# A sorted-edge message sum by counting matrices: four edge tiles share 39 columns of counts, in rounds of three gathered and three counted chunks

## The chip, the cores and the metric

The kernel runs on one core of a Trainium2 chip. The metric is the device time of one execution in microseconds; the number before the change is the median of three runs. Engines: TensorE (PE, with its weight loads as PEld), VectorE (DVE), ScalarE (ACT), GpSimd (POOL) and SyncE (SP, which only issues transfers here).

## The reference

Four graph layers run one after the other on 6250 nodes of 128 features and 100,000 edges sorted by destination. Each takes `h = max(layernorm(x), 0)` and adds its result to x: an attention layer, a four-head softmax layer, a filter layer over edge attributes, and a plain message sum followed by a two-layer perceptron. The change concerns the last, and the set-up of the third:

```python
agg = jax.ops.segment_sum(x[src], dst, num_segments=x.shape[0])
h = (1.0 + EPS) * x + agg
h = jnp.maximum(h @ W1 + b1, 0.0)
return h @ W2 + b2
```

So the last edge pass has to add, for each edge, the 128 features of its source node to the column of its destination node.

## The kernel before

Edges lie in tiles of 128 and chunks of C = 8 tiles: T = 784 tiles, 98 chunks; the last tiles are padding. Nodes are padded to 6656 (52 blocks of 128). Because edges are sorted by destination, a tile touches only a few neighbouring destination columns; `setup_phase` computes each tile's first destination (`base_i`), each edge's place behind it (`place_f`), and `narrow_i`, which is 1 when no tile spans more than 16 columns. `both_paths` (L839) reads that flag on each engine and takes the narrow path, or a general one that walks 52 windows over all chunks. The narrow path is what runs.

`mixed_sum_edges` (L1347) sums the messages in two ways at once. A *gathered* chunk has its 1024 source rows fetched from the table in memory by GpSimd, one indirect transfer for each tile, and TensorE multiplies each tile's rows by a one-hot of the places (`sums`, L1607; the one-hot is `make`, L1528); Vector adds the 128-column result to the accumulator `acc` (`add`, L1535). A *counted* chunk fetches nothing. For each of its tiles Vector makes two one-hots (`hots`, L1521): `low_hot`, which source row within a block of 128, and `key_hot`, which block and which of 16 places (52 x 16 = 832 columns). Their product on TensorE (`build`, L1619, two halves of 416 columns into two PSUM banks) is the count matrix of the tile. Scalar copies it to bf16 in SBUF (L1473). For a whole round TensorE then multiplies the node table, held in SBUF in three bf16 parts, by the counts: 3 x 52 products of 16 tiles x 16 columns = 256 columns (`multiply`, L1628), and Vector adds each tile's 16 columns to `acc` (`windows_of`, L1545).

A round is five chunks, three gathered and two counted (`ROUND, GATHERED = 5, 3`): 19 rounds, and three chunks over that are gathered. The products of a round run during the next round, a share of them behind each `build`. Which instruction follows which is written out by hand: Vector's and TensorE's `body` put `make`, `add`, `windows_of` and `sums` at fixed tile numbers t of the round. GpSimd runs up to two rounds ahead: six buffers of rows, each freed by `add`, and within a chunk its pairs of transfers wait for marks of the semaphore `counted` (`gather_behind`). Scalar copies counts two tiles behind; Vector makes one-hots up to four tiles ahead (`HOTS = 4`).

At the start SP loads the node table into the SBUF place of the second count buffer (L1400), after Vector has read the column numbers that GpSimd wrote there. In round 0 Scalar rounds it to bf16 in four slabs for each of three parts (`split`, L1455) and Vector subtracts each part from the rest (`leave`, L1515), between the one-hots and count copies of that round. Ahead of round 0 Vector computes `low` and `key` for all edges in eight full-width operations (L1506 to L1513). After the last round come its products, the left-over chunks, the windows of the last round, and the perceptron stage.

The pass before, `filter_edges` (L1667), begins with weights from memory and small Vector operations (L1940 to L1960); then GpSimd gathers, TensorE multiplies, Scalar and Vector work chunk by chunk. Vector's first operation on a chunk is `first_filter` (L1965).

## Time and profile before

| | us |
|---|---|
| median of 3 runs | 4212.73 (4206.16 to 4213.3) |
| the profiled execution's own time | 4209.2 |
| its span, first to last instruction | 4206.8 |
| PE busy | 3638.6 (86%) |
| PEld busy | 3000.7 (71%) |
| DVE busy | 2146.0 (51%) |
| ACT busy | 1406.1 (33%) |
| POOL busy | 2780.8 (66%) |
| granted TensorE clock, mean over the span | 0.688 |

A view in order of time gives start, length, engine, line, operation, output<-input, shape and count; in brackets stands the idle time of that engine before it and what ended it. Rows of the same kind that follow each other are merged: the length then runs from the first start to the last end, and a matmul's end lies some 0.17 us behind the start of the next one, because matmuls are pipelined; what a matmul costs in a stream is read from start to start. The table by stage gives for each stretch its length, then busy time and number of instructions of PE, PEld, DVE, ACT and POOL, the granted clock, the share of the DMA engines and GB/s. GpSimd's busy time leaves out the issue time between its instructions. The granted clock is a share of 2.4 GHz; the two levels seen are 1.0 and 0.5.

### The profile page before, as it was taken

The numbers are of one execution on the slowest core, as the hardware profiler recorded it, in microseconds if no ns is written. First come the engines' busy times: TensorE is split into PE (matmuls) and PEld (weight loads), VectorE is DVE, ScalarE is ACT, GpSimd is POOL, SyncE is SP. The second block draws the span as 40 slices with busy tenths as digits, with TensorE's granted clock in tenths as the row PEclk, the third lists the DMA queues.
The fourth block names the chain that finished last, engine by engine and source line by source line (L and its number), as shares of the span: only waits on it lengthen the run. The fifth ranks groups of instructions, "written<-read, shape, count | busy, mean of one in ns | idle before, by whom it ended". The sixth has DMA issues, their size and how long they took to land. (4 is left out here: it accounts for less than half of the span.)

```text
span 4206.8 us, 77142 instructions
## 1 busy us (share of the span) xinstructions
PE 3638.6 (86%) x20694; PEld 3000.7 (71%) x20695; DVE 2146.0 (51%) x6675; ACT 1406.1 (33%) x1987; POOL 2780.8 (66%) x2916
## 2 busy tenths in 40 slices
PE   3749999998579999999997868898888875999997
PEld 1539999998448888888887846565655553777776
DVE  4864444444555555555556744454544445444442
ACT  2310000000241111111114756666667654444442
POOL 4767777777347777777751047777777765777772
PEclk9755555555675555555557987778778776999998
DMA  4742222222463333232323153333333322111112
GB/s 146 241 125 54 54 54 54 54 54 54 118 235 80 80 78 80 78 80 77 80 60 99 45 150 101 106 109 104 106 104 109 108 76 68 52 52 51 51 51 53
DMA packets 259340, 371.46 MB, mean 88 GB/s; under 512 B 53950, under 2 KB 180469, under 8 KB 258933
## 3 DMA queue, kind: packets, MB, share of 16 engines
q0 software_dynamic: 90624, 185.78, 17.1%
q1 hardware_dynamic: 161001, 176.11, 13.8%
q10 hardware_dynamic: 7440, 6.55, 0.5%
q8 instruction: 94, 1.54, 0.2%
q14 instruction: 181, 1.48, 0.1%
HBM read 322.48 MB, written 45.75 MB: 88 GB/s over the span
## 5 line engine op out<-in xcount | busy, mean ns | idle before, releaser
L922 POOL DMA_INDIRECT m_rows<-table,e_idx x1048 | 1004.5, 959 | 329.6 <-issue 290.7
L922 POOL DMA_INDIRECT m_hT<-table,e_idx x560 | 529.9, 946 | 169.6 <-issue 146.6
L922 POOL DMA_INDIRECT e_rows<-table,e_idx x480 | 462.4, 963 | 144.7 <-issue 139.6
L1305 PE MATMUL e_agg<-e_weights,m_ones 128*128 128x32 f32 x1568 | 481.6, 401 | 0.0
L1305 PEld LDWEIGHTS e_agg<-e_weights,m_ones 128*128 128x128 f32 x1568 | 428.3, 333 | 0.0
L922 POOL DMA_INDIRECT m_more<-table,e_idx x336 | 318.4, 948 | 102.0 <-issue 85.6
L1631 PE MATMUL e_out<-e_counts,e_nodes 128*128 128x256 bf16 x2964 | 382.6, 279 | 0.0
L2195 PE MATMUL e_x<-e_key,e_rows_T 128*128 x1568 | 373.9, 420 | 2.5 <-DMA e_key<-key_dram 2.5
L1473 ACT ACTIVATE e_counts<-e_count 128x832 bf16<-128x832 f32 x304 | 262.4, 864 | 318.6 <-PE e_count L1624 318.6
L2195 PEld LDWEIGHTS e_x<-e_key,e_rows_T 128*128 128x128 f32 x1568 | 352.3, 330 | 9.7 <-issue 7.3
L1782 PE MATMUL e_z<-e_edge,e_w 128*128 128x512 f32 x392 | 256.4, 789 | 113.0 <-DVEq L1967 96.8
L1631 PEld LDWEIGHTS e_out<-e_counts,e_nodes 128*128 128x128 bf16 x2964 | 297.3, 100 | 79.6 <-issue 6.3
L1793 PEld LDWEIGHTS e_z<-e_w,e_filt 128*128 128x128 f32 x1568 | 244.3, 245 | 51.5 <-issue 51.5
L1304 PE MATMUL e_agg<-e_weights,m_more 128*128 128x16 f32 x896 | 264.3, 375 | 14.6 <-DVEq L1273 9.5
L1793 PE MATMUL e_z<-e_w,e_filt 128*128 128x128 f32 x1568 | 267.7, 341 | 0.0
L1304 PEld LDWEIGHTS e_agg<-e_weights,m_more 128*128 128x128 f32 x896 | 242.2, 330 | 33.5 <-issue 33.5
L1230 ACT ACTIVATE e_pl<-e_diff 128x8 f32<-128x8 f32 x98 | 20.6, 210 | 734.3 <-DVE e_diff L1264 734.3
L2156 ACT ACTIVATE e_p<-e_p 128x32 f32<-128x32 f32 x98 | 22.5, 229 | 684.6 <-DVEq L2324 684.6
L1804 PE MATMUL e_agg<-e_onehot,e_message 128*128 128x16 f32 x1568 | 235.2, 294 | 8.9 <-DVE e_message L1979 8.9
L1804 PEld LDWEIGHTS e_agg<-e_onehot,e_message 128*128 128x128 f32 x1568 | 225.3, 229 | 17.3 <-issue 9.2
L2219 PEld LDWEIGHTS e_agg<-e_weights,m_hT 128*128 128x128 f32 x928 | 199.0, 326 | 41.6 <-issue 41.6
L1782 PEld LDWEIGHTS e_z<-e_edge,e_w 128*128 128x128 f32 x392 | 85.9, 243 | 192.0 <-issue 89.7
(349 smaller groups left out, 6936.6 us busy)
## 6 DMA issues: line engine op xcount, KB each, us to landing
e_edge<-edge_T SPq DMA_DIRECT2D x98, 512.0 KB
lu_place<-lo_dram SPq DMA_DIRECT2D x49, 512.0 KB, 4.5
e_key<-key_dram SPq DMA_DIRECT2D x98, 256.0 KB
m_rows<-table,e_idx POOLq DMA_INDIRECT x1088, 2.5
key_dram<-key_out SPq DMA_DIRECT2D x13, 1024.0 KB, 4.7
m_hT<-table,e_idx POOLq DMA_INDIRECT x608, 2.5
e_rows<-table,e_idx POOLq DMA_INDIRECT x528, 2.6
table<-m_rows SPq DMA_DIRECT2D x26, 256.0 KB, 2.3
```

What stands on the lines that cost most here:

```text
L922: pool.indirect_dma_start(rows[:, t, :], None, table, bass.IndirectOffsetOnAxis(ap=idx[:, t:t + 1], axis=0)).then_inc(landed[t * len(lande ...
L1230: act.activation(pl[b][:, :, 0], diff[:], ACT.Exp).then_inc(p_ready, 1)
L1304: pe.matmul(to[:, 0, cols], s.rows[at.r][:, t, :], both[:, t, 0, :], start=False, stop=False)
L1305: ins = pe.matmul(to[:, 1:3, cols], m.ones[:], both[:, t, :, :], start=False, stop=(t == C - 1))
L1473: act.activation(counts[at.b][:, :, t * W_NARROW:(t + 1) * W_NARROW].rearrange("p (h n) w -> p h n w", h=2), count_ps[t % 2][:, :, 0:PART] ...
L1631: ins = pe.matmul(out_ps[b][:, 0:L * W_NARROW], nodes[:, part, block_no, :], counts[b][:, block_no, :], start=(i == 0), stop=(i == 3 * NB ...
L1782: ins = pe.matmul(z1[:, cols], w1[:], edge[at.b][:, cols], start=True, stop=True)
L1793: ins = pe.matmul(z2[at.b][:, cols], filt1[at.b][:, cols], w2[:], start=False, stop=(t % G4 == G4 - 1))
L1804: ins = pe.matmul(agg[at.b][:, ds(rel[t], W)], message[at.b][:, t * P:(t + 1) * P], s.onehot[at.b][:, t * W:(t + 1) * W], start=False, sto ...
L2156: act.activation(p[:], p[:], ACT.Exp).then_inc(p_ready, 1)
L2195: ins = pe.matmul(to[:, q * HEADS * W:(q + 1) * HEADS * W], rows_T[:, t, :], key[at.b][:, :, ds(rel[t], W)], start=True, stop=True)
L2219: ins = pe.matmul(to[:, :, ds(rel[t], W)], s.rows[at.r][:, t, :], part[:, q * HEADS * W:(q + 1) * HEADS * W], start=False, stop=(t == C - 1))
```

## The change

Rounds become six chunks, three gathered and three counted: 16 rounds and two chunks over. The four counted tiles of half a chunk (a *share*) now use one window of 39 destination columns that begins at the first tile's base. Within it tile i has a fixed place, `SHARE_FIRST` 0, 5, 12, 18 with widths 12, 18, 18, 21, so tiles overlap and their counts add up in PSUM. The count matrix of a share, 49 x 39 columns, is spread over four PSUM banks of 12 or 13 blocks. For each bank TensorE first multiplies a row of zeros into columns 12 to 39 of every block, which opens the bank, and then adds four products, one for each tile of the share. Scalar copies one bank for each step. A round has 6 shares, so `multiply` has 6 x 39 = 234 columns, over 49 blocks (the padding blocks go). Vector makes the four low one-hots of a share in one operation and adds six windows of 39 columns a round in place of sixteen of 16.

The keys are computed earlier: `plan_counts` runs on Vector in the set-up of `filter_edges`, with each tile's first and last destination loaded again, and also works out the flag `fits_i`, which takes the place of `narrow_i` in the last pass. The node table is loaded without waiting for the column numbers, 49 blocks of it, in two parts. Slabs are 15, 15, 14 and 5 blocks. The fixed places of `make`, `add`, `windows_of` and `sums` in the round are moved to match 24 steps.

```diff
-ROUND, GATHERED = 5, 3
+ROUND, GATHERED = 6, 3
+SHARE = 4
+SHARE_COLS = 39
+SHARE_FIRST, SHARE_WIDTH = (0, 5, 12, 18), (12, 18, 18, 21)
...
-def both_paths(eng, m, path):
-
-    narrow = eng.value_load(m.narrow_i[:], min_val=0, max_val=1)
+def both_paths(eng, m, path, flag=None):
+
+    narrow = eng.value_load((m.narrow_i if flag is None else flag)[:], min_val=0, max_val=1)
...
+def plan_counts(v, k, m, planned, tile_first, tile_last, plan, fit):
+
+    T = rounds_of(k)[0] * ROUND * C
+    assert T * P <= k.E
+    ch = Chain(v, planned)
+    of_share = lambda t: t[:, 0:T].rearrange("p (g i) -> p g i", i=SHARE)
+    first, last = plan[0][:], plan[1][:]
+    ch.add(v.tensor_copy(first, tile_first[:]))
+    ch.step(v.tensor_copy(last, tile_last[:]))
+    begins = of_share(first)[:, :, 0:1].to_broadcast([P, T // SHARE, SHARE])
+    ch.step(v.tensor_tensor(of_share(last), of_share(last), begins, ALU.subtract))
+    at = tile_first[:].bitcast(F32)
+    ch.step(v.tensor_tensor(of_share(at), of_share(first), begins, ALU.subtract))
+    for i in range(SHARE):
+        part = of_share(last)[:, :, i]
+        ch.add(v.tensor_scalar(part, part, float(1 - SHARE_FIRST[i] - SHARE_WIDTH[i]), None, ALU.add))
+        part = of_share(at)[:, :, i]
+        ch.add(v.tensor_scalar(part, part, -float(SHARE_FIRST[i]), None, ALU.add))
+    ch.wait()
+    ch.add(v.tensor_reduce(fit[:, 0:1], last[:, 0:T], AX.X, ALU.max))
+    ch.step(v.tensor_reduce(fit[:, 1:2], at[:, 0:T], AX.X, ALU.min))
+    ch.add(v.tensor_scalar(fit[:, 0:1], fit[:, 0:1], 0.0, None, ALU.is_le))
+    ch.step(v.tensor_scalar(fit[:, 1:2], fit[:, 1:2], 0.0, None, ALU.is_ge))
+    ch.add(v.tensor_copy(fit[0:1, 3:4], m.narrow_i[:]))
+    ch.step(v.tensor_tensor(fit[:, 2:3], fit[:, 0:1], fit[:, 1:2], ALU.mult))
+    ch.step(v.tensor_tensor(fit[0:1, 2:3], fit[0:1, 2:3], fit[0:1, 3:4], ALU.mult))
+    ch.add(v.tensor_copy(m.fits_i[:], fit[0:1, 2:3]))
+
+    whole_no, valid = tile_last[:], plan[1][:]
+    ch.step(v.tensor_scalar(whole_no, m.src_idx[:], P - 1, None, ALU.bitwise_and))
+    ch.step(v.tensor_copy(m.low[:], whole_no))
+    ch.step(v.tensor_scalar(whole_no, m.src_idx[:], 7, None, ALU.logical_shift_right))
+    ch.step(v.tensor_copy(m.key[:], whole_no))
+    for i in range(SHARE):
+        part = of_share(m.key[:])[:, :, i]
+        ch.add(v.scalar_tensor_tensor(part, part, float(SHARE_WIDTH[i]), of_share(at)[:, :, i], ALU.mult, ALU.add))
+    ch.step(v.tensor_scalar(valid, m.place_f[:], float(W_NARROW), None, ALU.is_lt))
+    ch.step(v.tensor_tensor(m.key[:, 0:T], m.key[:, 0:T], m.place_f[:, 0:T], ALU.add))
+    ch.step(v.scalar_tensor_tensor(m.key[:], m.key[:], 1.0, valid, ALU.add, ALU.mult))
+    ch.step(v.tensor_scalar(m.key[:], m.key[:], -1.0, None, ALU.add))
...
-    NB, NC = k.NB, k.NC
-    COLS = NB * W_NARROW
-    PART = COLS // 2
-    L = 2 * C
-    HOTS = 4
+    NB = -(-k.N // P)
     GATHER = GATHERED
+    L = (ROUND - GATHER) * C
+    SHARES = L // SHARE
+    SUMS = SHARES * SHARE_COLS
+    COLS = NB * max(SHARE_WIDTH)
+    HOTS = 2 * SHARE
+    banks = [NB * n // SHARE for n in range(SHARE + 1)]
     rounds, rest = rounds_of(k)
-    slab = [NB * n // 4 for n in range(5)]
+    CUT = 44
+    slab = [0, 15, 30, CUT, NB]
     shares = [NB * 3 * n // (L - 1) for n in range(L)]
+    assert max(banks[n + 1] - banks[n] for n in range(SHARE)) * SHARE_COLS <= 512 and CUT * 2 * P <= NB * SUMS
...
-        whole = counts[1][:].rearrange("p n w -> p (n w)").bitcast(F32).rearrange("p (n d) -> p n d", d=P)
-        low, key = sb("low", [P, k.T], F32), sb("key", [P, k.T], F32)
-        whole_no = counts[0][:].rearrange("p n w -> p (n w)").bitcast(I32)[:, 0:k.T]
-        valid = counts[0][:].rearrange("p n w -> p (n w)").bitcast(F32)[:, k.T:2 * k.T]
+        whole_head = counts[1][:].rearrange("p n w -> p (n w)")[:, 0:CUT * 2 * P].bitcast(F32).rearrange("p (n d) -> p n d", d=P)
+        whole_tail = sb("whole_tail", [P, NB - CUT, P], F32)
+        whole = lambda q: whole_head[:, slab[q]:slab[q + 1], :] if q < 3 else whole_tail[:]
         number = sb("number", [P, COLS], F16)
-        number_i = counts[1][:].rearrange("p n w -> p (n w)").bitcast(I32)[:, 0:COLS]
+        number_i = counts[0][:].rearrange("p n w -> p (n w)").bitcast(I32)[:, 0:COLS]
         number_b = sb("number_b", [P, P], BF16)
-        low_hot = [sb(f"low_hot{n}", [P, P], BF16) for n in range(HOTS)]
-        key_hot = [sb(f"key_hot{n}", [P, COLS], BF16) for n in range(HOTS)]
+        low_hot = [sb(f"low_hot{n}", [P, SHARE, P], BF16) for n in range(HOTS // SHARE)]
+        key_hot = [sb(f"key_hot{n}", [P, NB * SHARE_WIDTH[n % SHARE]], BF16) for n in range(HOTS)]
...
-        count_ps = [ps(f"count{n}", [P, 2, 512]) for n in range(2)]
+        count_ps = [ps(f"count{n}", [P, 512]) for n in range(SHARE)]
...
-                sp.wait_ge(number_ready, 2)
-                sp.dma_start(whole, table.rearrange("(n p) d -> p n d", p=P)).then_inc(whole_loaded, 16)
-                sp.wait_ge(whole_loaded, 16)
+                blocks = table.rearrange("(n p) d -> p n d", p=P)
+                sp.dma_start(whole_head, blocks[:, 0:CUT, :]).then_inc(whole_loaded, 16)
+                sp.dma_start(whole_tail[:], blocks[:, CUT:NB, :]).then_inc(whole_loaded, 16)
+                sp.wait_ge(whole_loaded, 32)
...
-                            steps_of = ((10, 12, 13), (16, 17, 18), (21, 23, 24))[j]
+                            steps_of = ((12, 14, 16), (20, 22, 24), (28, 30, 32))[j]
                             gather_behind(pool, slots[r], idx[at.b][:, j * C:(j + 1) * C], s.gathered[r], table, s.idx_seen,
-                                          [(counted, at.n * L + (t + 3 - 2 * L)) for t in steps_of])
+                                          [(counted, at.n * L + (t + 1 + SHARE - 2 * L)) for t in steps_of])
...
-                            act.wait_ge(counted, at.n * L + t + 3)
-                            act.activation(counts[at.b][:, :, t * W_NARROW:(t + 1) * W_NARROW].rearrange("p (h n) w -> p h n w", h=2),
-                                           count_ps[t % 2][:, :, 0:PART].rearrange("p h (n w) -> p h n w", w=W_NARROW),
-                                           ACT.Copy).then_inc(count_free, 1)
+                            share, bank = t // SHARE, t % SHARE
+                            blocks = slice(banks[bank], banks[bank + 1])
+                            act.wait_ge(counted, at.n * L + (t + 1 + SHARE))
+                            place = count_ps[bank][:, 0:(banks[bank + 1] - banks[bank]) * SHARE_COLS]
+                            act.activation(counts[at.b][:, blocks, share * SHARE_COLS:(share + 1) * SHARE_COLS],
+                                           place.rearrange("p (n w) -> p n w", w=SHARE_COLS), ACT.Copy).then_inc(count_free, 1)
...
                     def hots(at, t):
                         tile = at.n * (ROUND * C) + GATHER * C + t
-                        v.wait_ge(counted, 1 if at.static and at.n * L + t < HOTS - 2 else at.n * L + t + 3 - HOTS)
+                        if t % SHARE == 0 and not (at.static and at.n == 0 and t == 0):
+                            v.wait_ge(counted, at.n * L + t)
                         q = t % HOTS
-                        v.tensor_scalar(low_hot[q][:], number_b[:], low[:, ds(tile, 1)], None, ALU.is_equal).then_inc(hot_ready, 1)
-                        v.tensor_scalar(key_hot[q][:], number[:], key[:, ds(tile, 1)], None, ALU.is_equal).then_inc(hot_ready, 1)
+                        if t % SHARE == 0:
+                            v.tensor_tensor(low_hot[q // SHARE][:], number_b[:].unsqueeze(1).to_broadcast([P, SHARE, P]),
+                                            m.low[:, ds(tile, SHARE)].unsqueeze(2).to_broadcast([P, SHARE, P]), ALU.is_equal).then_inc(hot_ready, 1)
+                        v.tensor_scalar(key_hot[q][:], number[:, 0:NB * SHARE_WIDTH[q % SHARE]], m.key[:, ds(tile, 1)], None,
+                                        ALU.is_equal).then_inc(hot_ready, 1)
...
-                        for t, base in enumerate(bases_of(v, nc, k, m.base_i, chunk, None)):
-                            window = acc[:, ds(base, W_NARROW)]
-                            count = n * L + half * C + t
-                            cols = slice((half * C + t) * W_NARROW, (half * C + t + 1) * W_NARROW)
-                            v.wait_ge(window_added, count + L + L)
-                            v.tensor_tensor(window, window, out_ps[b][:, cols], ALU.add).then_inc(window_added, 1)
+                        for i in range(half * SHARES // 2, (half + 1) * SHARES // 2):
+                            base = v.value_load(m.base_i[0:1, ds((n * ROUND + GATHER) * C + i * SHARE, 1)], min_val=0, max_val=k.N - 1)
+                            window = acc[:, ds(base, SHARE_COLS)]
+                            v.wait_ge(window_added, n * SHARES + (i + 2 * SHARES))
+                            v.tensor_tensor(window, window, out_ps[b][:, i * SHARE_COLS:(i + 1) * SHARE_COLS], ALU.add).then_inc(window_added, 1)
...
-                            if t == 4 and not second:
+                            if t == 7 and not second:
                                 add(n - 1, 1 - b, 1 - b, 2)
-                            if t in (5, 12) and not third:
-                                windows_of(n - 2, b, 0 if t == 5 else 1)
-                            if t == 6:
+                            if t in (9, 18) and not third:
+                                windows_of(n - 2, b, 0 if t == 9 else 1)
+                            if t == 10:
                                 make(n, 1 - b, 1)
-                            if t == 9:
+                            if t == 15:
                                 add(n, b, b, 0)
-                            if t == 11:
+                            if t == 17:
                                 make(n, b, 2)
-                            if t == 14:
+                            if t == 23:
...
                     def build(at, t):
-                        q, count = t % HOTS, at.n * L + t
-                        pe.wait_ge(hot_ready, 2 * count + 2)
-                        pe.wait_ge(count_free, count + 1)
-                        for half in range(2):
-                            ins = pe.matmul(count_ps[t % 2][:, half, 0:PART], low_hot[q][:], key_hot[q][:, half * PART:(half + 1) * PART],
-                                            start=True, stop=True)
+                        share, bank = t // SHARE, t % SHARE
+                        first, last = banks[bank], banks[bank + 1]
+                        if bank == 0:
+                            pe.wait_ge(hot_ready, (SHARE + 1) * SHARES * at.n + (SHARE + 1) * (share + 1))
+                        pe.wait_ge(count_free, at.n * L + (t + 1))
+                        place = count_ps[bank][:, 0:(last - first) * SHARE_COLS].rearrange("p (n w) -> p n w", w=SHARE_COLS)
+                        rest_cols = SHARE_COLS - SHARE_WIDTH[0]
+                        pe.matmul(place[:, :, SHARE_WIDTH[0]:], m.zeros[:],
+                                  m.zeros[:, 0:rest_cols].unsqueeze(1).to_broadcast([1, last - first, rest_cols]), start=True, stop=False)
+                        for i in range(SHARE):
+                            q, width = share * SHARE % HOTS + i, SHARE_WIDTH[i]
+                            ins = pe.matmul(place[:, :, SHARE_FIRST[i]:SHARE_FIRST[i] + width], low_hot[q // SHARE][:, i, :],
+                                            key_hot[q][:, first * width:last * width].rearrange("p (n w) -> p n w", w=width),
+                                            start=False, stop=(i == SHARE - 1))
...
+                sp.dma_start(tile_first[:], k.dram["dst_first"].partition_broadcast(P)).then_inc(tiles_loaded, 16)
+                sp.dma_start(tile_last[:], k.dram["dst_last"].partition_broadcast(P)).then_inc(tiles_loaded, 16)
...
+                v.wait_ge(tiles_loaded, 32)
+                plan_counts(v, k, m, planned, tile_first, tile_last, plan, fit)
```

## Rows read from the trace of the kernel before

**Rows 1.** Table by stage: filter pass, rounds of the last pass.

```profile
2443.00:3485.00 1042.00, 867.33 (x4006) 601.08 (x4006) 509.40 (x838) 665.70 (x705) 762.88 (x796) 0.77 0.37 105
3543.00:4110.00 567.00, 547.07 (x4322) 442.90 (x4323) 237.38 (x951) 249.22 (x289) 422.69 (x457) 0.95 0.20 51
```

**Rows 2.** GpSimd in order of time, last pass; then the line of its copies.

```profile
3811.10 0.94 POOL L922 DMA_INDIRECT e_rows<-table,e_idx  x1 [0.30 <-issue]
3812.34 0.94 POOL L922 DMA_INDIRECT e_rows<-table,e_idx  x1 [0.30 <-issue]
...
L1430 POOL COPY e_idx<-m_src_idx x18: 207/218/445, 3575.4 to 4103.8; 128x24 int32 x16, 128x24 int32<-128x24 int32 x2
```

**Rows 3.** Order of time, TensorE, last pass, two stretches.

```profile
3811.74 1.25 PE L1631 MATMUL e_out<-e_counts,e_nodes 128*128 128x256 bf16 x10
3812.83 0.51 PE L1624 MATMUL e_count<-e_key_hot,e_low_hot 128*128 128x416 bf16 x2
3813.18 1.36 PE L1631 MATMUL e_out<-e_counts,e_nodes 128*128 128x256 bf16 x11
...
3815.11 1.95 PE L1615 MATMUL e_agg<-e_place_hot,e_rows 128*128 128x16 f32 x16 [0.40 <-DMA e_rows<-table,e_idx]
...
3817.44 2.34 PE L1631 MATMUL e_out<-e_counts,e_nodes 128*128 128x256 bf16 x10
...
3826.46 0.23 PE L872 MATMUL e_agg<-m_zeros 1*128 1x128 bf16 x1
...
3828.42 0.51 PE L1624 MATMUL e_count<-e_key_hot,e_low_hot 128*128 128x416 bf16 x2
```

**Rows 4.** Table of waits, 3560 to 4100 us: in total, times, longest.

```profile
PE e_agg L1615 <- DMA m_rows<-table,e_idx: 14.7, 18, 2.4
```

**Rows 5.** Order of time, TensorE, look-up stage.

```profile
152.01 1.40 PE L613 MATMUL lu_ps<-m_as_part,lu_onehot 128*128 128x52 bf16 x48 [0.90 <-DVE lu_onehot L582]
153.41 0.52 PE L606 MATMUL lu_away<-lu_away_of,lu_hi_T 17*128 17x416 bf16 x2
```

**Rows 6.** Order of time, Vector, last pass.

```profile
3802.37 0.24 DVE L1525 TENSOR_SCALAR e_low_hot<-e_number_b,e_low 128x128 bf16<-128x128 bf16 x1
3802.53 0.42 DVE L1526 TENSOR_SCALAR e_key_hot<-e_number,e_key 128x832 bf16<-128x832 f16 x1
3802.87 0.41 DVE L1525 TENSOR_SCALAR e_low_hot<-e_number_b,e_low 128x128 bf16<-128x128 bf16 x1
...
3810.14 2.30 DVE L1553 TENSOR_TENSOR m_hT<-m_hT,e_out 128x16 f32 x8 [0.36 <-issue]
```

**Rows 7.** Order of time, start of the last pass, all engines.

```profile
3493.50 0.75 SPq L1400 DMA_DIRECT2D e_counts<-table  x1
...
3510.13 1.59 ACT L1460 ACTIVATE e_nodes<-e_counts 128x1664 bf16<-128x1664 f32 x1 [26.15 <-DMA e_counts<-table]
...
3511.75 1.89 DVE L1519 TENSOR_TENSOR e_counts<-e_counts,e_nodes 128x1664 f32<-128x1664 f32 x1 [9.95 <-ACT e_nodes L1460]
...
3514.77 2.00 POOL L888 DMA_INDIRECT m_rows<-table,m_src_idx  x1 [0.30 <-issue]
...
3543.03 0.85 PE L1624 MATMUL e_count<-e_key_hot,e_low_hot 128*128 128x416 bf16 x2 [0.35 <-DVE e_key_hot L1526]
```

**Rows 8.** Order of time, end of the last pass.

```profile
4109.77 17.19 PE L1631 MATMUL e_out<-e_counts,e_nodes 128*128 128x256 bf16 x156
...
4138.20 3.59 PE L1615 MATMUL e_agg<-e_place_hot,e_rows 128*128 128x16 f32 x16 [4.97 <-DMA e_rows<-table,e_idx]
...
4148.91 0.81 SPq L2889 DMA_DIRECT2D o_w<-W  x2
```

**Rows 9.** Order of time, Vector: set-up of the filter pass, then the key chain.

```profile
2467.76 1.28 DVE L1965 SCALAR_TENSOR_TENSOR e_filt<-e_z,e_neg_b,e_low 128x1024 f32<-128x1024 f32 x1 [10.90 <-ACT e_low L1872]
...
3496.64 0.98 DVE L1510 SCALAR_TENSOR_TENSOR e_key<-e_key,m_place_f 128x784 f32<-128x784 f32 x1
3497.65 0.57 DVE L1511 TENSOR_SCALAR e_counts<-m_place_f 128x784 f32<-128x784 f32 x1
```

More of the change, by code:

```diff
@@ L1447, in narrow @@
                                      s.gathered[r - 1] if j else None)
-                both_paths(pool, m, lambda wide: gather_by_window(pool, k, m, s, table) if wide else narrow())
+                both_paths(pool, m, lambda wide: gather_by_window(pool, k, m, s, table) if wide else narrow(), m.fits_i)
             @block.scalar
@@ L1452, in narrow @@
                 def narrow():
-                    act.wait_ge(whole_loaded, 16)
+                    act.wait_ge(whole_loaded, 32)
                     def split(n):
@@ L1460, in split @@
                         act.activation(nodes[:, part, rows, :].rearrange("p n d -> p (n d)"),
-                                       whole[:, rows, :].rearrange("p n d -> p (n d)"), ACT.Copy).then_inc(part_ready, 1)
+                                       whole(q).rearrange("p n d -> p (n d)"), ACT.Copy).then_inc(part_ready, 1)
                     def body(at):
@@ L1500, in add @@
                         v.sem_inc(s.rows_free[at.r], 1)
[L1501 removed]
+                    v.wait_ge(whole_loaded, 32)
                     over_chunks_lagged(v, k, True, make, add, lambda w: next_window(v, m, windows, w))
                 def narrow():
[L1505 to L1513 removed]
                     def leave(n):
@@ L1587, in narrow @@
                         windows_of(rounds - 1, 1 - b, half)
-                    v.wait_ge(window_added, (rounds + 2) * L)
-                both_paths(v, m, lambda wide: wide_path() if wide else narrow())
+                    v.wait_ge(window_added, (rounds + 2) * SHARES)
+                both_paths(v, m, lambda wide: wide_path() if wide else narrow(), m.fits_i)
             @block.tensor
@@ L1630, in multiply @@
                             part, block_no = i // NB, i % NB
-                            ins = pe.matmul(out_ps[b][:, 0:L * W_NARROW], nodes[:, part, block_no, :], counts[b][:, block_no, :],
+                            ins = pe.matmul(out_ps[b][:, 0:SUMS], nodes[:, part, block_no, :], counts[b][:, block_no, :],
                                             start=(i == 0), stop=(i == 3 * NB - 1))
@@ L1652, in body @@
                                 multiply(n - 1, 1 - b, shares[t - 1], shares[t])
-                            if t in (5, 10):
-                                sums(n, at.half, b, 0 if t == 5 else 1)
-                    pe.sem_inc(counted, 2)
-                    pe.sem_inc(count_free, 2)
+                            if t in (8, 16):
+                                sums(n, at.half, b, 0 if t == 8 else 1)
+                    pe.sem_inc(counted, SHARE)
+                    pe.sem_inc(count_free, SHARE)
                     over_rounds(pe, k, body)
@@ L1701, in filter_edges @@
         consts, start, windows = sem("consts"), sem("start"), sem("windows")
+        tiles_loaded, planned = sem("tiles_loaded"), sem("planned")
+        tile_first, tile_last = sb("tile_first", [P, k.T], I32), sb("tile_last", [P, k.T], I32)
+        plan = [sb(f"plan{n}", [P, k.T], F32) for n in range(2)]
+        fit = sb("fit", [P, 4], F32)
         edge_ready = [sem(f"edge_ready{b}") for b in range(2)]
@@ L3028, in build @@
         nodes(whole, 3)
+        m.low, m.key = sbuf(whole, "low", [P, k.T], BF16), sbuf(whole, "key", [P, k.T])
+        m.fits_i = sbuf(whole, "fits_i", [1, 1], I32)
         filter_edges(nc, k, m, m.hT, k.table[3])
```

32 lines of the change are left out of this document (11 added, 21 removed).

## The prediction

> **What bounds the kernel now.** I read the stage table first, because the change lies in the last edge pass (3491 to 4149 us) and in the set-up of the pass before it. In the last pass TensorE is busy 547 of 567 us, but GpSimd, shown busy 423 us with 457 instructions, stands at its own limit too, because the issue time ahead of each is not counted [rows 1]. Its order of time shows it: gathers of 0.94 us start 1.25 us apart, and the 18 index copies, one a round, span 528.4 us, 31.1 us a round; 24 x 1.25 + one copy of about 1 us is 31 [rows 2]. TensorE's own round is shorter, by its start-to-start times at full clock [rows 3]: a product of 256 columns 0.109 us (10 in 1.09), a pair of counting products of 416 columns 0.35 us, the eight sums of a gathered chunk with their opening product 1.96 us (with the two waits ahead of it 2.05). So 156 x 0.109 + 16 x 0.35 + 3 x 2.05 = 17.0 + 5.6 + 6.2 = 28.8 us. The other 2.3 us are waits for gathered rows (14.7 us in 18 waits on one group of buffers) [rows 4] and stretches at the lower of the two clock levels (1.2 GHz), where ten products show 2.34 us instead of 1.25; the one in these rows comes right behind a sum that had waited 0.40 us [rows 3]. The granted clock averages 0.95 of 2.4 GHz [rows 1]. GpSimd sets the round, TensorE is 7% below it.
>
> **Rounds after the change.** T is 784 tiles in 98 chunks. Before: 19 rounds of 3 + 2 chunks and 3 chunks over; after: 16 rounds of 3 + 3 and 2 over. GpSimd's round stays 24 gathers, 31.1 us, but there are three rounds fewer. What TensorE's round becomes:
>
> *Products.* The blocks fall from 52 to 49 and the columns from 256 to 6 x 39 = 234: 147 products of 234/2.4 + 2.4 ns (what 109 ns leaves over 256/2.4) = 0.100 us, 14.7 us.
>
> *Counting.* Each tile fills a bank: one opening product of 27 columns a block, then four of 12, 18, 18 and 21, over 12 or 13 blocks: 1176 columns a tile in five products, where it was 832 in two. Nothing in the trace has just this shape. The lower bound is the column count, 1176/2.4 + 5 x 2.4 = 502 ns, 12.0 us a round. For short products with new weights each, the look-up stage has the nearest row: 48 products of 52 columns with 48 weight loads take 1.40 us, 29 ns each, so weights are loaded behind products far shorter than these [rows 5]. The upper bound is one such 29 ns more for each of the 120 products: 15.5 us. I take 12.0, because the 29 ns hold load and product together.
>
> The output is now cut into pieces of 12 to 27 columns that stand 39 apart. The look-up stage's pair of 416 columns writes 52-column pieces into places of more columns and takes 0.52 us [rows 5], the present counting pair writes one piece and takes 0.51 [rows 3]: cutting cost 2% there. Pieces with odd starts and odd widths no row shows; I add nothing, and price the other case as rival (b). The Trainium skill (Advanced Engine Details and Errata, PSUM Cachelines) says that any non-contiguous pattern slows matmuls significantly and wants every two consecutive elements adjacent. The row of the even pieces speaks against its first half; by the rule the time would be that of rival (b).
>
> *Sums.* Three chunks as before, 6.2 us. Together 14.7 + 12.0 + 6.2 = 32.9 us. To this I add 0.9 us for waits and low clock, under half of today's 2.3 (bounds 0 and 2.3): GpSimd needs 31.1 us of 33.8, so rows land ahead, and I assume that low stretches get fewer with the waits. Forecast round: 33.8 us, TensorE the bound.
>
> *Vector and Scalar in the round.* TensorE now waits for four tiles' one-hots at once, Vector for the share two back. Without sums a share lasts TensorE 4 x 0.50 + 25 x 0.10 = 4.5 us. Vector's work for one share: four key one-hots at 0.34 us (832 columns, start to start; the mean width is 845) and one low one-hot, 512 elements in place of 4 x 128. A 128-element one takes 0.16 us of pitch; at 1.13 ns an element, the rate of the subtraction in rows 7, it is 0.6 us [rows 6, 7]: 2.0 us. Into two of three such shares go three windows at 0.29 us each (eight in 2.30) plus a register load each, which I put at 0.3, and a place one-hot of 0.3: 4.1 us [rows 6]. That fits by 0.4 us. Where a sum's result is awaited in front of the last one-hot, TensorE's share lasts 6.6 us and Vector is done 3.7 us in. Scalar's copy shrinks from 832 to 478 elements, 0.46 us at the 0.96 ns an element of its splits [rows 7], with 1.4 us a tile to do it. So both are covered; if the register loads cost twice as much, 0.5 us comes out twice a round, 15 us in all.
>
> **Start of the pass.** Now: load of the node table 3493.5 to 3510.1, then twelve splits and subtractions of 1.6 and 1.9 us side by side with round 0, whose end shows in the first counting pair of round 1 at 3543.0 [rows 7]. The key chain on Vector goes (it ran under the load, so nothing is saved); the load starts without waiting for the number cast and leaves out 3 of 52 blocks, so it lands at about 3507.5. The subtractions total 3 x 49 x 128 x 1.13 ns = 21 us instead of 23. But round 0 has 24 tiles, and Vector and Scalar now meet only once a share: Scalar's next split waits for a copy that waits for four one-hots, two of which stand behind subtractions. Placed one behind the other by these rows, the last subtraction ends at 3549; then twelve countings at the lower clock (about 1.0 us each) and one sum (3.6) remain: round 0 ends at 3565, between 3556 (higher clock early) and 3572. That is 22 us later than now, for 8 tiles more.
>
> **End of the pass.** Now the last products end at 4127.0, the third left-over chunk waits 4.97 us for its rows, and the pass ends at 4148.9 [rows 8]. After: two left-over chunks, gathered long before, 6.5 us as the first two take now; then six windows instead of sixteen, 4 us: 10.5 us instead of 21.9.
>
> **The plan moved forward.** The set-up of the filter pass gets two loads of the tile bounds and some 32 Vector operations between 2456.9 and the first filter. Full-width ones cost 0.98 us with two tensors and 0.6 with one, the quarter-width ones about 0.25 (estimated from the 0.6): 2 x 0.6 + 2 x 1.0 + 8 x 0.25 + two reductions of 0.9 + eight small ones of 0.15 + (4 x 0.6 + 4 x 0.25 + 2 x 0.6 + 2 x 1.0) = 14.8 us. Vector waits there 10.9 us for Scalar anyway [rows 9], so the first filter slips 4 us; uncovered it would be 15. The filter pass itself is held by gathers (796 GpSimd instructions at 1.25 us are 995 of its 1042 us [rows 1, 2]), and these do not wait for the first filter; ends 0 and +15, I take +2.
>
> **Sum.** 3565 + 15 x 33.8 (507) + last sum and products (2.1 + 14.7) + 10.5 = 4099.3 against 4148.9 now: -49.6; with +2, -47.6. The profiled execution took 4209.2 us (span 4206.8 and 2.4 around it): 4161.6. It lay 3.5 us under the median of the runs, 4212.7, so 4165 for the median.
>
> **Rivals.** (a) A neighbour becomes the bound. GpSimd: during the start-up subtractions, which read two tensors from SBUF, gathers took 2.00 us instead of 0.94 [rows 2, 7]; the six low one-hots of a round become such operations (3.6 us), at full price 31.1 + 3.6 = 34.7. Vector at dearer register loads: 34.8. Both, or the low clock as often as now (+1.1 us): up to 36.4, 4165 + 15 x 2.6 = 4204. Against it: today's three place one-hots a round are of that kind, and the steady gathers take 0.94.
> (b) Slower: the cut, odd output costs. It acts on 24 x 1176 columns a round; the gain is gone when the round reaches 37.0 us (47.6/15 = 3.2 more), 27% on the 12.0 us of counting. At half rate it is +12 us a round, +180: 4345. For it: odd starts are new; against it: 2% in the row above, and today's 16-column sums start at any column without a visible spread. Near no change lies the case that key one-hots of 882 and 1029 columns lose the rate that 832 has: at 1.13 ns a share takes 4.0 us, 6.1 with windows, 1.6 over in two shares a round, +48: 4213.
> (c) More gain: full clock throughout and no stall, 32.9 us, round 0 ending at 3556: 4165 - 13.5 - 9 = 4142.
> (d) The flag says no and the general path runs: 52 windows over all chunks, tens of milliseconds. I worked the bounds out from the reference's inputs: all 192 shares of four tiles fit, each bound with a column to spare. 1%.
>
> **How the numbers follow.** Forecast (round 33.0 to 35.3): 60%, 4153 to 4187. (a) beyond that, 4187 to 4204: 14%. (c): 9%. (b) and (d): 17%, of which 12% end slower and 5% near nothing. Range 4140 to 4204, a good 8 in 10. A measurement of this kernel tells no more than 0.2% (8 us) from no change: faster 0.83, same 0.05, slower 0.12.
>
> **What would show it.** Index copies 33 to 35 us apart instead of 31.1 and no wait of sums for rows: TensorE is the bound. The five counting products of a tile 0.50 us from start to start; 0.6 or more is (b). Round 1 starting near 3565; the pass ending 10 us after its last product; the first filter near 2471. Waits of counting for key one-hots are Vector's part of (a). A round above 37 us makes the forecast wrong.

## The result: 2.2% slower, TensorE's round at 43.0 us

After the change the kernel takes 4304.6 us (4302.3 to 4307.2) beside 4212.4 (4206.2 to 4213.3) before: ratio 1.022, 95% interval 1.020 to 1.024. The forecast was 4165 us, in a range of 4140 to 4204; the prediction was wrong by 140 us, and in sign.

The table by stage of the kernel after (stretch, us, busy time of PE, PEld, DVE, ACT and POOL with instructions, granted clock, DMA share, GB/s), filter pass and rounds of the last pass, as [rows 1] of before:

```profile
2443.00:3485.00 1042.00, 868.35 (x3998) 600.43 (x3998) 522.19 (x869) 663.58 (x701) 765.40 (x795) 0.77 0.37 106
3575.00:4214.00 639.00, 639.00 (x4743) 462.80 (x4743) 230.25 (x614) 207.16 (x358) 343.76 (x365) 0.89 0.14 37
```

The filter pass is what it was. In the rounds the profile shows TensorE busy without a break, and its granted clock has fallen from 0.95 to 0.89. The index copies (minimum, median, maximum in ns; first and last start) and the waits from 3600 to 4215 us (engine, instruction, what it waited for; us in all, times, longest), for [rows 2, 4]:

```profile
L1479 POOL COPY e_idx<-m_src_idx x15: 202/208/220, 3572.6 to 4147.1; 128x24 int32 x12, 128x24 int32<-128x24 int32 x2, 128x16 int32<-128x16 int32 x1
```

```profile
ACT e_counts L1525 <- PE e_count L1675: 414.5, 346, 3.5
DVE e_low_hot L1569 <- PE e_count L1675: 237.7, 85, 5.2
...
POOL m_rows L925 <- PE e_count L1675: 80.5, 24, 5.2
```

The copies stand 41.0 us apart in the mean, the first two 32, as GpSimd starts two rounds ahead, and 39 to 45 after that. ScalarE, VectorE and GpSimd all wait for TensorE's counts, and no sum waits for rows any more: TensorE is the bound, as forecast. Its rounds last 43.0 us: the first opening of round 1 starts at 3569.65, the products behind the last round and one sum of 2.0 us at 4216.62 (both rows below), and (4216.62 - 2.0 - 3569.65)/15 = 43.0. What its round costs shows in its order of time, for [rows 3]: start, us, engine, line, operation, tile, count. First a stretch at full clock, with the weight loads of the same stretch behind it, then one at the lower level.

```profile
3857.38 0.32 PE L1671 MATMUL e_count<-m_zeros 1*128 1x324 bf16 x1
3857.62 0.55 PE L1675 MATMUL e_count<-e_key_hot,e_low_hot 128*128 128x144 bf16 x4
3858.01 0.77 PE L1683 MATMUL e_out<-e_counts,e_nodes 128*128 128x234 bf16 x6
3858.72 0.33 PE L1671 MATMUL e_count<-m_zeros 1*128 1x351 bf16 x1
3858.98 0.58 PE L1675 MATMUL e_count<-e_key_hot,e_low_hot 128*128 128x156 bf16 x4
```

```profile
3857.37 0.09 PEld L1671 LDWEIGHTS e_count<-m_zeros 1*128 1x128 bf16 x1 [0.19 <-ACT e_counts L1525]
3857.62 0.28 PEld L1675 LDWEIGHTS e_count<-e_key_hot,e_low_hot 128*128 128x128 bf16 x4 [0.16 <-issue]
3857.90 0.62 PEld L1683 LDWEIGHTS e_out<-e_counts,e_nodes 128*128 128x128 bf16 x6
```

```profile
3816.64 0.23 PE L875 MATMUL e_agg<-m_zeros 1*128 1x128 bf16 x1
3816.80 1.97 PE L1659 MATMUL e_agg<-e_place_hot,m_rows 128*128 128x16 f32 x16
3818.70 0.46 PE L1671 MATMUL e_count<-m_zeros 1*128 1x324 bf16 x1
3819.09 0.91 PE L1675 MATMUL e_count<-e_key_hot,e_low_hot 128*128 128x144 bf16 x4
3819.79 1.38 PE L1683 MATMUL e_out<-e_counts,e_nodes 128*128 128x234 bf16 x6
```

At full clock six products last 0.71 us to the next opening (3858.01 to 3858.72), seven 0.81: 0.10 us each, as forecast, and 0.11 us over. The opening takes 0.25 us to the first counting product (0.24 and 0.26 in these rows), for 324/2.4 = 0.135 us of columns. The loads say where the rest goes: that of the zeros starts only when the opening starts, 0.19 us after the load before it, and the next one again waits 0.16 us, though other loads lie under products. The ScalarE copy in the bracket, which frees the bank, isn't the reason: the same wait stands ahead of the openings in the first experiment, and there the gap is gone. So an opening costs 0.11 + 0.25 = 0.36 us where 0.14 was entered. The four counting products take 0.39 us instead of 0.36. A tile is 0.75 us, not 0.50; a round 24 x 0.75 + 14.7 + 6.2 = 38.9 us at full clock. The other 4.1 us of the 43.0 are the lower clock: 30 stretches between 3575 and 4215 us in which six products take up to 1.4 us (11 such stretches in the rounds of before). The one above follows a sum that had waited for nothing.

Start and end of the pass, all engines, for [rows 7 to 9]:

```profile
2470.19 1.28 DVE L2025 SCALAR_TENSOR_TENSOR e_filt<-e_z,e_neg_b,e_low 128x1024 f32<-128x1024 f32 x1 [0.80 <-DVE m_key L1389]
...
3495.62 0.75 SPq L1448 DMA_DIRECT2D e_counts<-table  x1
...
3569.65 0.46 PE L1671 MATMUL e_count<-m_zeros 1*128 1x324 bf16 x1
...
4216.62 15.12 PE L1683 MATMUL e_out<-e_counts,e_nodes 128*128 128x234 bf16 x147
...
4243.71 0.20 DVE L1597 TENSOR_TENSOR m_hT<-m_hT,e_out 128x39 f32 x1 [0.56 <-DVE m_hT L1597]
...
4244.79 0.91 SPq L2949 DMA_DIRECT2D o_w<-W  x2
```

The first filter starts 2.4 us later than before, the load of the node table 2.1; round 1 opens at 3569.65 and the last products end at 4231.7.

### The profile page after: what moved, and what is told of

It reads as the page before. It is cut to its first block and busy times, and to the rows that moved or that the text cites. A ratio compares the mean times of both kernels' runs of the same rounds, so it can differ in the third digit from the quotient of the medians.

```text
span 4301.7 us, 76953 instructions
## 1 busy us (share of the span) xinstructions
PE 3750.2 (87%) x21224; PEld 3030.9 (70%) x21225; DVE 2153.4 (50%) x6343; ACT 1364.9 (32%) x2067; POOL 2713.3 (63%) x2833
## 5 line engine op out<-in xcount | busy, mean ns | idle before, releaser
L925 POOL DMA_INDIRECT m_rows<-table,e_idx x992 | 953.4, 961 | 405.1 <-issue 283.0
L925 POOL DMA_INDIRECT e_rows<-table,e_idx x464 | 450.9, 972 | 181.1 <-issue 135.4
L1525 ACT ACTIVATE e_counts<-e_count 128x468 bf16<-128x468 f32 (+1 forms) x384 | 222.2, 579 | 468.7 <-PE e_count L1675 468.7
L1683 PE MATMUL e_out<-e_counts,e_nodes 128*128 128x234 bf16 x2352 | 329.3, 283 | 0.0
L1683 PEld LDWEIGHTS e_out<-e_counts,e_nodes 128*128 128x128 bf16 x2352 | 251.1, 107 | 28.3
L1307 PEld LDWEIGHTS e_agg<-e_weights,m_more 128*128 128x128 f32 x896 | 242.2, 330 | 33.9 <-issue 33.9
L1675 PE MATMUL e_count<-e_key_hot,e_low_hot 128*128 128x216 bf16 (+5 forms) x1536 | 245.4, 292 | 0.0
```

The lines of the kernel that those rows point to most:

```text
L925: pool.indirect_dma_start(rows[:, t, :], None, table, bass.IndirectOffsetOnAxis(ap=idx[:, t:t + 1], axis=0)).then_inc(landed[t * len(lande ...
L1307: pe.matmul(to[:, 0, cols], s.rows[at.r][:, t, :], both[:, t, 0, :], start=False, stop=False)
L1525: act.activation(counts[at.b][:, blocks, share * SHARE_COLS:(share + 1) * SHARE_COLS], place.rearrange("p (n w) -> p n w", w=SHARE_COLS), ...
L1675: ins = pe.matmul(place[:, :, SHARE_FIRST[i]:SHARE_FIRST[i] + width], low_hot[q // SHARE][:, i, :], key_hot[q][:, first * width:last * wid ...
L1683: ins = pe.matmul(out_ps[b][:, 0:SUMS], nodes[:, part, block_no, :], counts[b][:, block_no, :], start=(i == 0), stop=(i == 3 * NB - 1))
```

## Experiments

One theory and two rivals stood at the start: that the openings pay because their weights fill one of 128 rows; that they pay by their columns; that whatever comes first into a bank pays. A "low stretch" below is a run of groups of products at about twice their full-clock time, counted in the order of time. A kernel's time that is first given without a range is that of one execution.

**Openings of 128 rows of zeros.** Same columns, same places (in the diffs from here on, `...` marks a cut, and numbers stand where the code has their names):

```diff
-  pe.matmul(place[:, :, 12:], m.zeros[:],  m.zeros[:, 0:27] ... to_broadcast([1, blocks, 27]), start=True, stop=False)
+  pe.matmul(place[:, :, 12:], zero_rows[:], zero_rows[:, 0:27] ... to_broadcast([P, blocks, 27]), start=True, stop=False)
```

> The changed kernel, with the opening product reading 128 rows of zeros as weights and as moving data, in place of one row; same 324 or 351 columns, same places. Theory: it is the one-row weights that cost 0.11 us ahead of an opening and 0.11 us behind it, because neither their load nor the next one runs under a product. Then the opening takes 0.14 to 0.15 us to the first counting product instead of 0.25, the gap ahead of it goes, 24 x 0.215 = 5.2 us a round less: 43.0 -> 37.8 us, 4226 us in all, lower still if the stretches at the lower clock get fewer. Rival 1, the opening is slow by its columns (a moving operand that repeats one piece, an output in cut pieces): no change, 4296 to 4313. Rival 2, whatever product comes first into a bank that ScalarE has just read pays: no change, 4296 to 4313.

4166 us. Of a repeat, for an interval, I expected:

> The changed kernel with 128-row openings once more, unchanged, for an interval: 4160 to 4172 us, 0.8 to 1.2% under the kernel before.

4160.4 us (4155.5 to 4164.5), ratio to before 0.989 (0.987 to 0.990). Order of time of TensorE and the row of the rounds (columns as above), first run:

```profile
3802.09 0.77 PE L1685 MATMUL e_out<-e_counts,e_nodes 128*128 128x234 bf16 x6
3802.70 0.31 PE L1673 MATMUL e_count<-e_zero_rows 128*128 128x324 bf16 x1
3802.84 0.54 PE L1677 MATMUL e_count<-e_key_hot,e_low_hot 128*128 128x144 bf16 x4
```

```profile
3575.00:4080.00 505.00, 505.00 (x4737) 459.24 (x4736) 231.71 (x612) 206.71 (x357) 356.39 (x370) 1.00 0.19 47
```

The gap ahead is gone (six products 0.61 us), the opening takes 0.14 us, a round 33.9 us (clearing product of one sum to that three later, 3808.09 to 3841.98). The other half came unasked: the granted clock is 1.00, with no low stretch at all. I had expected 4226 us with the low clock as it was; the further 60 us go with the clock. Nothing but the rows of zeros differs (of the weights and of the moving data, which share them), so these make both prices, and both rivals, which expected no change, fall.

**One row, fewer columns.** Only columns 12 to 17 are opened, which neither tile 0 nor tile 3 holds; tiles in the order 0, 3, 1, 2:

```diff
-  pe.matmul(place[:, :, 12:], m.zeros[:], ... [1, blocks, 27] ...)
-  for i in range(SHARE):
+  pe.matmul(place[:, :, 12:18], m.zeros[:], ... [1, blocks, 6] ...)
+  for i in (0, 3, 1, 2):
```

> The changed kernel with the opening still of one row but only 6 columns a block wide (columns 12 to 17, which neither tile 0 nor tile 3 holds), tiles in the order 0, 3, 1, 2: 72 or 78 columns instead of 324 or 351. Theory (a fixed price of one-row weights): only the columns go, 252/2.4 = 0.105 us a tile, 2.5 us a round: 40.5 us, 4267 us, and from an opening to the first counting product 0.14 us at full clock, for 0.03 us of columns. Rival 1 (price by the column): 0.248 x 21/27 = 0.193 us a tile, 4.6 us a round, 4235 us. Rival 2: 4267.

```profile
3802.63 0.77 PE L1683 MATMUL e_out<-e_counts,e_nodes 128*128 128x234 bf16 x6
3803.34 0.21 PE L1671 MATMUL e_count<-m_zeros 1*128 1x72 bf16 x1
3803.48 0.55 PE L1675 MATMUL e_count<-e_key_hot,e_low_hot 128*128 128x144 bf16 x4
```

4219 us, nearer to the rival's 4235 than to 4267. The rows decide otherwise: the opening still takes 0.14 us for 0.03 us of columns, and the gap stays (six products 0.71 us). What made the time fall further is the clock, 0.97, with 9 low stretches in place of 30; rounds without one last 36.2 us (clearing product to that three later), as 24 x (0.11 + 0.14 + 0.39) + 14.7 + 6.2 = 36.3 says.

**32 and 64 rows.**

> The changed kernel with openings of 32 rows of zeros (weights and moving data), 324 or 351 columns. Where the fixed price belongs to any weights that fill less than the array: gap of 0.11 us ahead and 0.25 us to the first counting product stay, 38.9 us a round at full clock, 4235 us without low stretches, 4305 with as many as with one row (30 between 3575 and 4215 us). Where only a single row pays: as with 128 rows, 4166 us.

> The same with 64 rows. Where anything under 128 rows pays: 38.9 us a round at full clock, 4235 to 4305 us by the low stretches. Where it doesn't: 4166 us.

4280 and 4276 us. The opening with 32 rows, in order of time:

```profile
3854.27 0.77 PE L1685 MATMUL e_out<-e_counts,e_nodes 128*128 128x234 bf16 x6
3854.98 0.32 PE L1673 MATMUL e_count<-e_zero_rows 32*128 32x324 bf16 x1
3855.23 0.55 PE L1677 MATMUL e_count<-e_key_hot,e_low_hot 128*128 128x144 bf16 x4
```

The same 0.11 us ahead and 0.25 us for the opening, with 64 rows too. The low stretches are 21 and 20, the granted clock 0.94 in both. So it isn't the single row: weights of 1, 32 and 64 rows pay the same fixed price, those of 128 none. Rows between 64 and 128 were not run.

**Two openings in a row.** Banks 0 and 1 of a share are opened together ahead of bank 0's products, then 2 and 3; one row as in the change.

```diff
-  pe.wait_ge(count_free, at.n * L + (t + 1))
-  pe.matmul(... bank ..., start=True, stop=False)
+  if bank % 2 == 0:
+      pe.wait_ge(count_free, at.n * L + (t + 2))
+      for o in (bank, bank + 1): pe.matmul(... o ..., start=True, stop=False)
```

> The changed kernel with the same one-row openings of 324 or 351 columns, but two banks opened one behind the other ahead of the first bank's counting products, none ahead of the second's. If the price lies in going from 128-row weights to one-row weights and back, a pair pays it once: about 0.22 us for every second tile less, 12 x 0.22 = 2.6 us a round, 4265 us, or less with fewer low stretches; the second opening of a pair starts about 0.14 us behind the first. If every one-row product pays for itself: no change, 4296 to 4313 us.

```profile
3853.45 0.78 PE L1687 MATMUL e_out<-e_counts,e_nodes 128*128 128x234 bf16 x6
3854.06 0.57 PE L1679 MATMUL e_count<-e_key_hot,e_low_hot 128*128 128x156 bf16 x4
3854.47 0.88 PE L1687 MATMUL e_out<-e_counts,e_nodes 128*128 128x234 bf16 x7
3855.28 0.46 PE L1675 MATMUL e_count<-m_zeros 1*128 1x324 bf16 x2
3855.67 0.55 PE L1679 MATMUL e_count<-e_key_hot,e_low_hot 128*128 128x144 bf16 x4
```

4241 us. A pair takes 0.39 us for 0.27 us of columns: 0.12 us over, once; the gap of 0.11 us stands ahead of the pair only, and six products ahead of a tile without opening take 0.61 us. The price is that of going from 128-row weights to fewer and back, not of each such product. There are 18 low stretches, and the clock is 0.93.

**The kernel before with an opening added.** Ahead of each counting pair, which still starts its bank, one product of 324 columns: of one row, then of 128.

```diff
+  pe.matmul(count_ps[t % 2][:, 0, 0:324], m.zeros[:], m.zeros[:, 0:27] ... to_broadcast([1, 12, 27]), start=True, stop=True)
   for half in range(2):
```

> The kernel before, with a one-row opening product of 324 columns put ahead of each pair of counting products (the pair still starts the bank, so nothing else changes): the suspected cost by itself. Theory: 16 x (0.11 + 0.25) = 5.7 us more of TensorE a round, 28.8 -> 34.5, with today's waits and low clock 36.8 at most: 3.4 to 5.7 us above GpSimd's 31.1 in 19 rounds, 4277 to 4320 us. Rival 1: 4.0 us more, 32.8 to 35.1 us a round, 4245 to 4290. Rival 2: the pair is first into its bank already, the opening adds its 0.145 us of columns, 2.3 us a round, TensorE at 31.1: 4212 to 4256.

> The kernel before with an opening of 128 rows of zeros and 324 columns ahead of each pair, where the run with one row took 4322 us. Theory (the rows make the price, not the extra product): 16 x 0.145 = 2.3 us more of TensorE a round, 28.8 -> 31.1, level with GpSimd's 31.1; with none to 2.3 us of waits and low clock 4212 to 4256 us, and no more low stretches than the 11 of the kernel before. Rival (one more product ahead of a bank's first brings the gaps and the clock down, whatever its rows): about 4320.

```profile
3806.95 1.25 PE L1633 MATMUL e_out<-e_counts,e_nodes 128*128 128x256 bf16 x10
3808.13 0.31 PE L1623 MATMUL e_count<-m_zeros 1*128 1x324 bf16 x1
3808.38 0.52 PE L1626 MATMUL e_count<-e_key_hot,e_low_hot 128*128 128x416 bf16 x2
```

```profile
3804.55 1.36 PE L1636 MATMUL e_out<-e_counts,e_nodes 128*128 128x256 bf16 x11
3805.75 0.31 PE L1626 MATMUL e_count<-e_zero_rows 128*128 128x324 bf16 x1
3805.89 0.51 PE L1629 MATMUL e_count<-e_key_hot,e_low_hot 128*128 128x416 bf16 x2
```

4322 us with one row (first fence), 2 us over the range I expected: ten products last 1.18 us to the opening instead of 1.09, the opening 0.25. With the 34 low stretches, clock 0.91, a round takes 37.5 us (its index copies at 3838.3 and, eight rounds on, 4138.6), 0.7 over the upper end of what I expected. With 128 rows (second fence) 4209 us beside 4205 for the kernel before, clock 1.00 and no low stretch from 3560 to 4110 us; GpSimd's 31.1 us a round have room for the 16 extra products there.

**Unbroken output.** With 128-row openings, every product writes one piece from the bank's start:

> The changed kernel with 128-row openings, every product of a bank now writing one unbroken piece from the bank's start (the four tiles' counts then lie on top of each other, so the sums it makes are not the reference's); the opening covers all 468 or 507 columns. With the pieces, four counting products take 0.378 us for 828 columns, 33 ns over 828/2.4 = 345. If the cut output makes that surplus: 0.355; if not: 0.378. The wider opening adds 0.06 us a tile either way, 1.4 us a round: 4166 + 21 less 8 = 4179 us, or 4187.

```profile
3856.48 0.36 PE L1672 MATMUL e_count<-e_zero_rows 128*128 128x468 bf16 x1
3856.68 0.52 PE L1676 MATMUL e_count<-e_key_hot,e_low_hot 128*128 128x144 bf16 x4
3857.03 0.77 PE L1684 MATMUL e_out<-e_counts,e_nodes 128*128 128x234 bf16 x6
```

The four products take 0.35 us; cut in pieces, 0.37 to 0.38 (4175 us in all, with the wider opening). So cutting the output costs about 0.02 us in 0.375, 6%, 0.5 us a round: there, but far from the 27% of rival (b). The Trainium skill (Advanced Engine Details and Errata, PSUM Cachelines) has non-contiguous patterns slow matmuls significantly; measured here it is these 6%.

**No opening at all.** Tile 0 is made 18 columns wide and starts the bank; tile 3 fills the rest of it, columns 18 to 38; tiles 1 and 2 only add:

```diff
-SHARE_FIRST, SHARE_WIDTH = (0, 5, 12, 18), (12, 18, 18, 21)
+SHARE_FIRST, SHARE_WIDTH = (0, 5, 12, 18), (18, 18, 18, 21)
...
-  pe.matmul(place[:, :, 12:], m.zeros[:], ..., start=True, stop=False)
-  for i in range(SHARE):
+  for i in (0, 3, 1, 2):
...
-      start=False, stop=(i == SHARE - 1))
+      start=(i == 0), stop=(i == 2))
```

> The changed kernel without opening products: tile 0 is made 18 columns wide and starts the bank, then tile 3 (columns 18 to 38, the rest of the bank), then tiles 1 and 2, which only add. 900 columns a bank in four products instead of 1152 in five. Theory (one-row weights): counting takes 900/2.4 + 4 x 10 ns = 0.415 us a tile instead of 0.75 with its gap, 24 x 0.335 = 8.0 us a round less: 43.0 -> 35.0 us at the present clock, 4184 us; where the low stretches go too, TensorE needs 31 us and GpSimd's 31.1 us bounds the round: 4130 to 4140 us. Rival 1 (the opening's columns are slow): its 0.248 us goes, 0.03 comes, the 0.11 us gap stays: 37.8 us, 4226. Rival 2 (first product into a bank pays): only 0.105 us of columns a tile goes: 40.5 us, 4267.

4116.2 us (4112.9 to 4122.2), ratio to before 0.977 (0.976 to 0.979): faster than both kernels, and 14 us under the lowest time I had expected. Rounds, index copies, TensorE in order of time:

```profile
3575.00:4037.00 462.00, 461.52 (x4356) 431.25 (x4355) 237.90 (x608) 203.84 (x353) 347.75 (x362) 1.00 0.19 50
```

```profile
L1479 POOL COPY e_idx<-m_src_idx x15: 208/290/413, 3577.5 to 4024.7; 128x24 int32 x12, 128x24 int32<-128x24 int32 x2, 128x16 int32<-128x16 int32 x1
```

```profile
3801.16 0.57 PE L1672 MATMUL e_count<-e_key_hot,e_low_hot 128*128 128x216 bf16 x4
3801.57 0.88 PE L1680 MATMUL e_out<-e_counts,e_nodes 128*128 128x234 bf16 x7
```

Counting takes 0.41 us a tile, the clock is 1.00, and the 15 copies stand (4024.7 - 3577.5)/14 = 31.9 us apart; TensorE's own round, from one sum's clearing product to that three later (3805.55 to 3836.73), is 31.2 us. GpSimd's rounds are now the longer ones, but it starts two rounds ahead, and no sum waits for rows: TensorE still sets the pace. Its repeat, beside a version whose three clearing products a round have 128 rows of zeros too:

> The kernel without openings once more, unchanged, beside the one with full-row clears: 4110 to 4125 us, 2.0 to 2.4% under the kernel before.

> The kernel without openings, and in it the three clearing products a round that open the sums of a gathered chunk (one row of zeros, 128 columns) made with 128 rows of zeros. By the fixed price each gives back about 0.2 us, 0.6 us of TensorE's 31.2 a round. GpSimd's rounds of 31.9 us set the pace there, so the time stays within 8 us of the run without openings; were TensorE still the bound, 16 x 0.6 = 10 us less.

4120.5 us (0.979 of before, 0.977 to 0.980) and 4114.2 us (0.978, 0.977 to 0.980): no difference that these times can tell. The trace of the version with full-row clears tells more, a clearing product among counting products and the sum of the last left-over chunk:

```profile
3804.30 0.57 PE L1674 MATMUL e_count<-e_key_hot,e_low_hot 128*128 128x216 bf16 x4
3804.70 0.22 PE L1657 MATMUL e_agg<-e_zero_rows 128*128 128x128 bf16 x1
3804.76 1.91 PE L1661 MATMUL e_agg<-e_place_hot,m_rows 128*128 128x16 f32 x16
...
4043.53 3.59 PE L1661 MATMUL e_agg<-e_place_hot,m_rows 128*128 128x16 f32 x16 [5.19 <-DMA m_rows<-table,e_idx]
```

Four counting products take 0.40 us up to the clearing product and no gap follows them; the clearing product takes 0.06 us, where with one row it took 0.15 us behind a gap of 0.10. So the 0.2 us a sum come back, and TensorE's round falls from 31.2 to 30.7 us. Over 15 rounds that is 7 us, but the last left-over chunk now waits 5.2 us for its rows, where it waited for none: what GpSimd's longer rounds leave behind comes due at the end of the pass. The expectation that GpSimd sets the pace held for the time, not round by round.

## Why the prediction was wrong, point by point

The forecast's own sum had the pass end at 4101.3 us (4099.3 and 2 for the plan); it ended at 4244.8, 143.5 later. By its terms:

- *Plan moved forward*: near. First filter forecast near 2471, measured 2470.19. The pass itself began 3.7 us later where +2 was taken (GpSimd's first instruction in it, 3491.88 before and 3495.59 after); the load is only 2.1 later because it no longer waits for the number cast.
- *Start of the pass*: 3569.65 where 3565 + 2 was forecast, 2.7 late.
- *Rounds*: this is the step that failed, 43.0 us against 33.8, 15 x 9.2 = 138 of the 143.5 us. Products (0.10 us) and sums were sized rightly; counting was not. An opening costed by its columns is short by 0.22 us, 24 times a round: 5.3 us. The upper bound, 15.5 us for counting, did not hold the 18.0 measured: its 29 ns a product [rows 5] came from products of 128 rows. Counting's other products add 0.03 us a tile, 0.7 us a round, 0.5 of it the cut output.
- *Low clock*: the second step that failed. It was assumed to become rarer, since waits would go. The waits went; the low stretches rose from 11 to 30, for 4.1 us a round where 0.9 was entered for waits and clock together.
- *End of the pass*: 13.1 us behind the last product instead of 10.5. The two left-over sums with their adds took 7.3 us where 6.5 was entered, the windows 5.8 where 4 was: they start 0.76 us apart, 0.56 of it VectorE idle, where 0.29 and a register load of 0.3 were taken.
- *Rivals*: (b) named the right operation group and outcome (slower, counting products dearer than their columns, round above 37.0) by the wrong mechanism. (a), (c) and (d) did not come: no neighbour bound the round, and the general path did not run. The low clock that (a) allowed, as often as before, came nearly three times as often; the 36.4 us of (a) do not follow from its own terms.

The row that could have told it was in the trace of before. A sum there begins with the same kind of product, one row of zeros:

```profile
3578.43 0.52 PE L1624 MATMUL e_count<-e_key_hot,e_low_hot 128*128 128x416 bf16 x2
3578.88 0.22 PE L872 MATMUL e_agg<-m_zeros 1*128 1x128 bf16 x1
3579.03 1.96 PE L1615 MATMUL e_agg<-e_place_hot,e_rows 128*128 128x16 f32 x16
```

The pair needs 0.35 us, so the clearing product starts 0.10 us late; and it takes 0.15 us for 128/2.4 = 0.053 us of columns: 0.20 us over its columns, in the kernel's own rounds. The version with full-row clears gave just this back. The prediction folded it into the 2.05 us of a sum, as two waits ahead of it, and never asked why the gap stood there in every sum [rows 3]. [rows 5] held a second trace of it: the 48 products of 52 columns are followed by a pair with 17 rows, 47 of them start 26 ns apart, and only the last takes 0.19 us, so the 29 ns are 26 and a gap ahead of the pair (0.16 us here, 0.09 ahead of an earlier pair; whether a wait has part in it isn't shown). The Trainium skill (TensorEngine Tiling (Array Packing), Key Properties) says that changing the tiling mode, not merely the tile, drains TensorE. The traces fit that: 0.11 us ahead and 0.11 behind for 1, 32 and 64 rows, once for two such products in a row, none at 128. That products of few rows run in another mode is not shown by any row; that their rows make the price is.

With the openings at 128 rows the round was 33.9 us and the time 4160 us. That the forecast's 33.8 and 4165 lie beside these is partly chance: the clock at 1.00 left the 0.9 us entered for waits and clock unused, and about as much came from terms put at nothing, the cut output among them.

Left open: why openings of few rows bring the lower clock. The runs show that they do (1.00 at 128 rows; 0.89 to 0.97 at 1, 32 and 64, with 9 to 34 low stretches, fewest with the shortest openings). Three one-row clearing products a round alone did not (1.00 without openings). The profile shows TensorE busy throughout, but 0.22 us of each opening hold no column; whether these pauses or the few rows do it, no run separates. The two prices, of the opening and of the clock, are told apart by rows, not by a run of its own each.

## What to carry to other kernels

Price a product by the rows of its weights as well as its columns: before adding one of 64 rows or fewer to a stream of 128-row products, look in the trace for any such product and read the gap ahead of it and its start-to-start time. Pad zeros to 128 rows, set few-row products one behind another, or let a real product open the bank, by choosing widths and an order in which the first two products cover it. A bound taken from a row holds only for operations that share that row's shape in every dimension, rows too.

## What the hardware showed unexpectedly

- Going to weights of 1, 32 or 64 rows and back cost about 0.22 us beyond the columns, with one row for 72 columns as for 324.
- With TensorE shown busy all the time, it was granted 0.89 with one-row openings and 1.00 with the same openings at 128 rows; the kernel before, with waits, has 0.96 from 3545 to 4110 us, and 1.00 from 3560 us on when 16 extra 128-row products a round fill it (4209 us beside 4205).
- Output cut in pieces of 12 to 21 columns cost about 0.02 us in 0.375 over four products.
